# Three tiles through W1 by chunk, b1 copied into the W1 banks, the two passes of n on Pool, and the loads of the filter and W2 reordered

**Profile.** One profiled execution on the slowest core, in us unless ns is written; L12 is line 12 of the kernel. 1 busy time (PEld: TensorE's weight loads), 2 busy tenths in 40 slices (PEclk: granted clock), 3 DMA queues, 4 the chain that ended last, 5 costly groups with the idle time before them and its releaser, 6 DMA issues.

```text
span 1392.5 us, 28416 instructions; the slowest of 8 cores (1379.7 to 1392.5 us)
## 1 busy us (share of the span) xinstructions
PE 1320.3 (95%) x9183; PEld 803.4 (58%) x9183; DVE 1021.3 (73%) x1929; ACT 772.5 (55%) x1151; POOL 499.0 (36%) x313
## 2 busy tenths in 40 slices
PE   3599998999999979999999999999999999999998
PEld 1244444444444656666666666666666666666653
DVE  6545654766763687878888788888887888888874
ACT  2337666356666675555555555555555555555540
POOL 3321111354654014424333343243342533334335
PEclk9889999999999999999999999999999999999999
DMA  9978999438987202322242132321431223213223
GB/s 270 303 260 277 323 321 299 143 107 278 278 249 249 76 17 40 76 54 63 50 104 63 47 67 72 77 63 47 93 75 49 63 57 97 63 46 73 71 56 91
DMA packets 86128, 177.82 MB, mean 128 GB/s; under 512 B 40888, under 2 KB 41032, under 8 KB 85984
## 3 DMA queue, kind: packets, MB, share of 16 engines
q1 hardware_dynamic: 63376, 96.88, 22.0%
q10 hardware_dynamic: 17792, 61.77, 14.6%
q0 software_dynamic: 4816, 17.37, 8.0%
HBM read 124.28 MB, written 42.81 MB: 120 GB/s over the span
## 4 chain that ended last, share of the span: by engine, by line
PE 84%; DMA 8%; SPq 2%; issue 2%; ACT 2%; DVE 1%; ACTq 0%; POOL 0%; DVEq 0%; POOLq 0%
PE bk L648 31%; PE bk L666 15%; PE bk L668 8%; PE bT L668 8%; PE bk L571 6%; PE bk L573 6%; PE bk L631 3%; PE bk L632 3%; DMA q<-fw1t 3%; DMA q<-fw2t 2%; DMA Tz<-scr_T 2%; PE bC L613 2%; SPq L347 2%; DMA scr_T<-stg 1%; PE bT L544 1%
## 5 line engine op out<-in xcount | busy, mean ns | idle before, releaser
L648 PE MATMUL bk<-nTw,q 128*128 128x258 bf16 x4096 | 496.3, 273 | 11.2 <-DVE y L1094 10.7
L830 ACT ACTIVATE tapA<-bk,cb_c,cw_c 128x256 f32<-128x256 f32 x512 | 287.5, 562 | 362.6 <-PE bk L648 345.2
L648 PEld LDWEIGHTS bk<-nTw,q 128*128 128x128 fp8e4 x4096 | 398.9, 98 | 112.4 <-issue 19.3
L666 PE MATMUL bk<-q,n2T 128*128 128x512 fp8e4 x1024 | 388.1, 379 | 1.7 <-DVE n2T L1144 1.6
L1087 DVE SCALAR_TENSOR_TENSOR tapA<-bk,cw_c,tapA 128x256 f32<-128x256 f32 x512 | 241.0, 479 | 150.1 <-ACT tapA L830 148.3
L532 POOL TENSOR_TENSOR qt<-h2a,s2b 128x1024 f32<-128x1024 f32 x64 | 157.2, 2462 | 332.0 <-DVE n2T L1144 180.4
L532 POOL TENSOR_TENSOR qt<-h2b,s2b 128x1024 f32<-128x1024 f32 x64 | 158.3, 2484 | 254.7 <-DVE n2T L1144 160.3
L1094 DVE SCALAR_TENSOR_TENSOR y<-bk,cw_c,tapA 128x256 f32<-128x256 f32 x512 | 221.8, 473 | 0.3
L571 PE MATMUL bk<-W1s,xnT 128*128 128x512 bf16 x512 | 198.6, 388 | 7.2 <-DVE W1s L984 5.4
L573 PE MATMUL bk<-W1s,xnT 128*128 128x512 bf16 x512 | 198.1, 387 | 0.0
L668 PE MATMUL bk<-q,n2T 128*128 128x512 fp8e4 x512 | 194.0, 379 | 0.0
(11 more groups left out here) (106 smaller groups left out, 1324.9 us busy)
## 6 DMA issues: line engine op xcount, KB each, us to landing
stg<-fw2t ACTq DMA_DIRECT2D x40, 512.0 KB, 10.7
xr<-xin SPq DMA_DIRECT2D x33, 512.0 KB, 12.9
scr_r<-rt SPq DMA_DIRECT2D x32, 512.0 KB, 7.3
ro<-scr_r SPq DMA_DIRECT2D x32, 512.0 KB, 3.6
ro<-xin POOLq DMA_DIRECT2D x32, 512.0 KB, 6.0
out<-ro SPq DMA_DIRECT2D x32, 512.0 KB, 2.8
q<-fw1t ACTq DMA_DIRECT2D x31, 512.0 KB, 12.6
q<-fw2t ACTq DMA_DIRECT2D x24, 512.0 KB, 14.9
```

Of the source, the lines that this page charges most:

```text
L648: i = e.matmul(bank[:, 0:258], q1[:, kc * HID + hc * 128:kc * HID + (hc + 1) * 128], nTw[:, o:o + 258], start=(kc == 0), stop=(kc == KC - 1))
L666: e.matmul(b0[:, 0:512], lhs, q2[:, hc * D:hc * D + 512], start=(hc == 0), stop=(hc == HC - 1))
L830: e.activation(tapA[:, (k % 4) * WIN:(k % 4 + 1) * WIN], bank[:, 1:1 + WIN], Act.Identity, bias=cbc[:, hc:hc + 1], scale=cwc[:, hc * 3 + 1 ...
```

**Timings so far.**

| | before |
|---|---|
| time, median of 3 | 1393.63 us |
| time of the profiled execution; its span | 1394.03 us; 1392.5 us |
| spans of the eight cores | 1379.7 to 1392.5 us |
| busy PE; DVE; ACT; POOL | 1320.3; 1021.3; 772.5; 499.0 us |
| DMA share and rate, 140 to 210 us | 0.98 to 1.00, 321 to 322 GB/s |
| PE busy in 210 to 250 us, granted clock | 34.48 of 40 us, 0.96 |
| PE busy in 350 to 450 us | 100.00 of 100 us |

**Computes.**

```python
xn = layernorm(x)                                  # x: 4 x 8192 x 1024, f32
h = xn @ W1 + b1                                   # W1: 1024 x 2048
a, g = split(h, 2, axis=-1)
conv = depthwise_conv15(a * sigmoid(g), softmax(conv_shared_weight))
attn = conv @ W2 + b2                              # W2: 1024 x 1024
def bit_linear(x, w):                              # n = round(x * 127/max|x|) per row
    return act_quant(x) @ weight_quant(w).T        # w to {-1, 0, 1} / scale, scale = 1/mean|w|
ffn = bit_linear(silu(conv3(bit_linear(xn, w1))), w2)   # w1: 4096 x 1024, w2: 1024 x 4096
out = x + attn + ffn
```

**Patch.** Tiles 0 to 2 go through W1 chunk by chunk of the contraction, three tiles to a chunk; the casts of W1 are dealt out anew over three engines. The filter's store and its Toeplitz load move from SyncE's queue to ScalarE's, and W2 is loaded ahead of the stores of n. From tile 3 on b1 is no longer added by matmuls: ScalarE and VectorE copy it into the banks ahead of the W1 matmuls, which accumulate on it. From tile 5 on both passes that make n run on Pool. The sum of |w| moves from tile 17 to 19, and seven buffers instead of four take the late weight loads.

```diff
-SUM_AT = 17
-QU_FROM = 18
+LATE_SLOTS = (1, 2, 5, 3, 6, 7, 0, 1, 2, 3, 7, 0, 1, 2, 3, 0)
+SUM_AT = 19
+QU_FROM = 20
...
-    return r % 4 if r >= 33 else r % RING
+    return LATE_SLOTS[r - 33] if r >= 33 else r % RING
...
 def qu_step(p):
-    return 5 if p in (21, 25, 29, 31) else 4
+    return 4 if p == QU_FROM else 5
 def mu_step(p):
-    return {4: 4, 15: 5}.get(p, 5 + p % 2)
+    return {4: 3, 5: 4, 9: 4, 13: 4, 17: 4}.get(p, 5)
+V_CASTS = ((0, 0), (0, 6), (1, 7))
+A_CASTS = ((0, 1), (0, 3), (0, 5), (0, 7), (1, 1), (1, 3), (1, 5))
+P_CASTS = ((0, 2), (0, 4), (1, 0), (1, 2), (1, 4), (1, 6))
...
+    def cast_wait(e, s, kc):
+        for sem_, casts in ((v_w1, V_CASTS), (a_w1, A_CASTS), (p_w1, P_CASTS)):
+            if (s, kc) in casts:
+                e.wait_ge(sem_, casts.index((s, kc)) + 1)
     def w2_load(e, kc):
-        if kc % 2 == 0:
-            e.wait_ge(v_w1, kc // 2 + 1)
-        else:
-            e.wait_ge(a_w1, kc // 2 + 1)
+        cast_wait(e, 0, kc)
         e.dma_start(out=land[kc], in_=W2_h[kc * 128:(kc + 1) * 128, :]).then_inc(d_w2[kc], 16)
     def sp(e):
         sp_x(e, 0)
         sp_x(e, 1)
-        w1_load(e, 0, 0)
         sp_x(e, 2)
-        for kc in range(2, KC, 2):
+        for kc in range(0, KC, 2):
             w1_load(e, 0, kc)
-        for kc in range(KC - 2):
+        e.wait_ge(p_set, 4)
+        e.dma_start(out=scr_n[120:128, :], in_=zrow[0:8, :]).then_inc(d_z, 16)
+        for kc in range(4):
             w1_load(e, 1, kc)
         sp_x(e, 3)
-        for kc in range(KC - 2, KC):
+        for kc in range(4, KC):
             w1_load(e, 1, kc)
-        e.wait_ge(v_f, 1)
-        e.dma_start(out=scr_T.rearrange("(t c) -> t c", t=128), in_=Zs).then_inc(d_t1, 16)
         sp_x(e, 4)
-        e.wait_ge(p_set, 4)
-        e.dma_start(out=scr_n[120:128, :], in_=zrow[0:8, :]).then_inc(d_z, 16)
+        w2_load(e, 0)
+        w2_load(e, 1)
+        sp_x(e, 5)
+        for kc in range(2, 5):
+            w2_load(e, kc)
         sp_n(e, 0)
         sp_n(e, 1)
-        sp_x(e, 5)
-        for kc in range(4):
+        for kc in range(5, KC):
             w2_load(e, kc)
+        sp_x(e, 6)
         sp_n(e, 2)
-        sp_x(e, 6)
-        e.wait_ge(d_t1, 16)
-        e.dma_start(out=Tz[:, 0:NH * TW - 1],
-                    in_=scr_T[0:128 * (NH * TW - 1)].rearrange("(t c) -> t c", t=128)).then_inc(d_t2, 16)
-        for kc in range(4, KC):
-            w2_load(e, kc)
...
+    def pool_n(e, p):
+        c = (p % 4) * 24
+        e.wait_ge(v_qd, p - 4)
+        e.tensor_scalar(xn[:], xn[:], lnc[:, c + 19:c + 20], MAGIC, Alu.mult, Alu.add).then_inc(p_nr, 1)
+        e.wait_ge(p_nr, p - 4)
+        e.wait_ge(d_n[p % 3], 16 * (p // 3))
+        e.tensor_scalar(nbf[:, (p % 3) * D:(p % 3 + 1) * D], xn[:], -MAGIC, lnc[:, c + 18:c + 19],
+                        Alu.add, Alu.mult).then_inc(p_n, 1)
...
+        for p in range(5, NT):
             if p == QU_FROM:
                 for _, u in clip_units(p):
                     pool_clip(e, u)
             if p + 3 < NT:
                 pool_rstd(e, p + 3)
-            if p + 2 < NT and p >= 5:
+            if p + 2 < NT:
                 pool_xb(e, p + 2)
-            if p > QU_FROM:
-                for _, u in clip_units(p):
-                    pool_clip(e, u)
+            units = clip_units(p) if p > QU_FROM else []
+            for _, u in units[:2]:
+                pool_clip(e, u)
+            if p + 2 < NT:
+                pool_n(e, p + 2)
+            for _, u in units[2:]:
+                pool_clip(e, u)
...
+    def pe_b1_row(e, n):
+        q = B1_ORDER[n]
+        if n:
+            e.wait_ge(a_b1, n)
+        e.matmul(bC[:, 0:512], onesb[32 * q:32 * q + 32, :], brow[32 * q:32 * q + 32, :],
+                 start=True, stop=True, skip_group_check=True).then_inc(t_b1, 1)
+    def pe_w1_chunk(e, p, s, kc):
+        g, a = w1_banks(p, s)
+        if kc == 0:
+            e.wait_ge(a_xT, p + 1)
+            if s == 1:
+                e.wait_ge(v_gl[0], p + 1)
+        if p == 0:
+            cast_wait(e, s, kc)
+        lhs = xnT_of(p)[:, kc * 128:(kc + 1) * 128]
+        w = W1s[:, kc * E2:(kc + 1) * E2]
+        e.matmul(g[:, 0:512], lhs, w[:, D + 512 * s:D + 512 * s + 512], start=(kc == 0), stop=False,
+                 skip_group_check=True)
+        e.matmul(a[:, 0:512], lhs, w[:, 512 * s:512 * s + 512], start=(kc == 0), stop=False,
+                 skip_group_check=True)
+        if kc == KC - 1:
+            pe_bias_half(e, p, s)
+            if 3 * s + p < 4:
+                pe_b1_row(e, 3 * s + p)
...
-                if p >= 3:
-                    e.wait_ge(v_gl[s], p)
-                    e.wait_ge(v_gl[1], p - 2)
-                elif s == 1:
-                    e.wait_ge(v_gl[0], p + 1)
-            if p == 0:
...
-    def pe_bias(e, p):
-
-        e.wait_ge(v_gl[1], p)
-        for b, q in ((0, 2), (1, 0), (2, 3), (3, 1)):
-            i = e.matmul(bk[b][:, 0:512], onesb[32 * q:32 * q + 32, :], brow[32 * q:32 * q + 32, :],
-                         start=(b >= 2), stop=(b < 2), skip_group_check=True)
-        i.then_inc(t_w[0], 1)
-
...
     def pe(e):
         e.wait_ge(d_id, 16)
         pe_tx(e, 0)
-        pe_w1(e, 0, 0, range(0, 5))
         pe_tx(e, 1)
-        pe_w1(e, 0, 0, range(5, KC))
-        pe_bias_half(e, 0, 0)
-        pe_w1(e, 1, 0, range(0, 4))
+        pe_w1_chunk(e, 0, 0, 0)
+        pe_w1_chunk(e, 1, 0, 0)
         pe_tx(e, 2)
-        pe_w1(e, 1, 0, range(4, KC))
-        pe_bias_half(e, 1, 0)
-        pe_w1(e, 2, 0, range(0, KC))
-        pe_bias_half(e, 2, 0)
-        pe_w1(e, 0, 1, range(0, KC))
-        pe_bias_half(e, 0, 1)
-        pe_w1(e, 1, 1, range(0, KC))
-        pe_bias_half(e, 1, 1)
-        pe_tx(e, 3)
-        pe_w1(e, 2, 1, range(0, KC))
-        pe_bias_half(e, 2, 1)
+        pe_w1_chunk(e, 2, 0, 0)
+        for kc in range(1, KC):
+            for p in range(3):
+                pe_w1_chunk(e, p, 0, kc)
+        for kc in range(KC):
+            for p in range(3):
+                pe_w1_chunk(e, p, 1, kc)
+            if kc == KC - 3:
+                pe_tx(e, 3)
         for p in range(3, NT):
-            nx = p + 1 < NT
             if p % 2 == 1 and p >= 5:
                 pe_w2(e, p - 4)
-            if nx:
+            if p > 3 and p + 1 < NT:
                 pe_tx(e, p + 1)
-            if is_conv(p) and p != SUM_AT:
+            if is_conv(p):
                 pe_conv(e, p, 0)
+            pe_w1(e, p, 0, range(0, KC))
+            if p == 3:
+                pe_tx(e, 4)
             if p == SUM_AT:
                 e.wait_ge(v_sp, 1)
-                e.wait_ge(a_cT, 4 * ((SUM_AT - 3) // 2))
+                e.wait_ge(a_xT, SUM_AT + 2)
                 for k3 in range(3):
-                    i = e.matmul(bC[:, 0:2], onesb[:], rsp[:, 2 * k3:2 * k3 + 2], start=(k3 == 0), stop=(k3 == 2))
+                    i = e.matmul(bTf[:, 0:2], onesb[:], rsp[:, 2 * k3:2 * k3 + 2], start=(k3 == 0), stop=(k3 == 2))
                 i.then_inc(t_sc, 1)
-            pe_w1(e, p, 0, range(0, KC))
-            pe_bias(e, p)
-            if p == SUM_AT:
-                e.wait_ge(v_qs, 1)
-                pe_conv(e, p, 0)
...
+    def act_b1_row(e, n):
+        q = B1_ORDER[n]
+        e.wait_ge(t_b1, n + 1)
+        e.activation(b1s[:, 512 * q:512 * (q + 1)], bC[:, 0:512], Act.Copy).then_inc(a_b1, 1)
+    def act_b1_gate(e, p, s):
+        e.wait_ge(a_sg[s if p > 3 else 1], p if p > 3 else s + 1)
+        e.wait_ge(a_b1, 4)
+        e.activation(w1_banks(p, s)[0][:, 0:512], b1s[:, 512 * (2 + s):512 * (3 + s)], Act.Copy).then_inc(a_pg[s], 1)
...
         e.dma_start(out=idb[:], in_=idb_h[:]).then_inc(d_id, 16)
+        e.dma_start(out=fex, in_=csw_h[:]).then_inc(d_c, 16)
+        w1_load(e, 0, 1)
+        w1_load(e, 0, 3)
         e.dma_start(out=rt[:, 512:1026], in_=b1_h[:]).then_inc(d_b1, 16)
-        e.dma_start(out=fex, in_=csw_h[:]).then_inc(d_c, 16)
-        for kc in range(1, KC, 2):
-            w1_load(e, 0, kc)
+        w1_load(e, 0, 5)
+        w1_load(e, 0, 7)
+        act_xT(e, 0)
         e.wait_ge(v_fs, 1)
         e.activation(fex, fex, Act.Exp).then_inc(a_exp, 1)
-        act_w1(e, 0, (1,))
-        act_xT(e, 0)
-        act_w1(e, 0, (3, 5))
         act_xT(e, 1)
-        act_w1(e, 0, (7,))
+        e.wait_ge(d_id, 16)
+        e.activation(sg[:, 0:1], idb[:, 0:1], Act.Sigmoid)
+        act_w1(e, 0)
+        act_w1(e, 1)
+        e.wait_ge(v_f, 1)
+        e.dma_start(out=scr_T.rearrange("(t c) -> t c", t=128), in_=Zs).then_inc(d_t1, 16)
         act_xT(e, 2)
+        act_w1(e, 2)
+        act_w1(e, 3)
         act_sig(e, 0, 0)
+        act_b1_row(e, 0)
+        e.wait_ge(d_t1, 16)
+        e.dma_start(out=Tz[:, 0:NH * TW - 1],
+                    in_=scr_T[0:128 * (NH * TW - 1)].rearrange("(t c) -> t c", t=128)).then_inc(d_t2, 16)
+        act_w1(e, 4)
         act_sig(e, 1, 0)
-        act_w1(e, 1, (1, 3))
+        act_b1_row(e, 1)
         act_sig(e, 2, 0)
```

(197 more changed lines are left out.)

1 line of the change is left out of this document (added).

**Outcome.** The edit cost 0.76% of the run time.

The changed kernel takes 1404.0 us against 1393.2 us on the same chip: slower by 0.76% (ratio 1.0076, 95% interval 1.0055 to 1.0096). The profiled execution took 1404.01 us, with spans of 1390.9 to 1402.4 us.

The account below looks back on a forecast made before the run. Up to the sum at tile 17 TensorE and the DMA engines (about 320 GB/s) bind, then TensorE alone. Gains of up to 20, 10 and most of 5.5 us, gross 35, less 13, save 22: 1372 us, range 1360 to 1385.

Parts of the forecast that it names:

- The wait for the Toeplitz load goes, and up to 20 us are won at the start: Start: the first conv's 15.19 us wait for the Toeplitz load goes; first conv near 52 us, not 72.24; up to 20 us.
- the W1 pass should end near 47 us: Start, tiles 0 to 2: the DMA-paced pass through W1 ends near 47 us instead of 54.
- Four bias matmuls a tile, 0.33 us: TensorE's chain: each of 30 tiles drops four bias matmuls, 0.33 us a tile, 10 us in all.
- The idle time around the sum, 5.5 us, mostly goes: Around the sum of |w|: of 5.5 us idle between 210 and 250 us, most goes.
- Two tiles more of x, n and stored rows ahead of the sum, minus 8 us: Ahead of the later sum of |w|: about 2.5 MB more must pass first, costing 8 us at 320 GB/s.
- ScalarE fuller, 10.9 us against a tile of 11.2: Each tile: with two new bank copies of about 0.6 us ScalarE has 10.9 us of work; TensorE waits for those copies.
- The strongest way to slower: ScalarE paces the tiles at 13 us, and 30 tiles lose 45 us: Tiles: ScalarE's fixed-order work sets about 13 us each; 45 us lost against 20 gained, time 1418; no chance of its own.
- From tile 19 on TensorE alone binds: Kernel before, behind the sum of |w| at tile 17: only TensorE limits the time from tile 19; no size given.

**Why the prediction was wrong.**

The change was forecast to save 22 us (1372 us, with 0.07 for slower by over 2%); it cost some 11 us (ratio 1.0076). The main cause of the outcome lies behind tile 24: from the start of its transposes on TensorE to the first FFN matmul it took 150.1 us on the slowest core instead of 123.3. Two things make up that loss, on that core in about equal parts. The passes that make n were put on Pool between its clips, which closes a ring of waits through ScalarE and VectorE of about 14 us a tile, longer than TensorE's 12: with the DMA transposes issued earlier, moving n behind the clips and nothing else cut this stretch from 135.6 to 121.4 us (135.5 to 135.8 and 119.8 to 121.8 over the eight cores). And the two DMA transposes of the first FFN windows, issued at tiles 24 and 28 among the weight loads, landed in 30.2 and 27.4 us and held those loads back: issued at tiles 18 and 20 they landed in 5.7 us and gave back 14.5 us of the stretch. That part differs by core, from nothing (135.6 us on the core where they landed in 15.6 and 15.8 us) to these 14.5. Before the change the same transposes landed in 21.0 and 6.2 us and TensorE showed no wait. Why the changed kernel no longer absorbs them was not taken apart; the late quantizing has a share, since with only the old schedule of the sum and the quantizing put back the stretch was 133.5 us, at the price of 13.3 us ahead of tile 24.

Point by point:

- *The wait for the Toeplitz load goes, and up to 20 us are won at the start.* The wait went, but the gain did not come. The step that failed is "the W1 pass should end near 47 us": it ended at 66, since VectorE waited 13.5 us for the store of tile 0's n, issued behind five W2 loads, with the last W1 cast behind that wait. The move of W2 ahead of those stores was in the diff, and the sum had no term for who waits for them. With the two stores put ahead the wait was 0.4 us, the first conv started at 51.9 us as forecast, and the first FFN matmul came 14.2 us earlier than in the changed kernel. Even so the 20 us were too many: at tile 6 the lead over the kernel before was 12.4 us, as TensorE waited 6.2 us for Pool's bf16 rows of the next two tiles.
- *Four bias matmuls a tile, 0.33 us.* Right, if a little small: a pair of tiles fell from 24.7 to 23.9 us, 0.42 us a tile.
- *The idle time around the sum, 5.5 us, mostly goes.* It goes, and was sized too small: of the 17.0 us won from tile 6 to tile 24 the bias makes some 7.5 (18 tiles of 0.42 us), and about 9.5 are left for this term. Before, the pairs of tiles from 14 to 20 took 28.5, 29.7 and 25.7 us against 24.7 elsewhere.
- *Two tiles more of x, n and stored rows ahead of the sum, minus 8 us.* Not seen. TensorE waited 0.3 us in all from 100 to 256 us, and with the two stores put ahead the whole gain still reached the first FFN matmul.
- *ScalarE fuller, 10.9 us against a tile of 11.2.* The copies cost 0.605 us, as estimated, but the tile is 12.0 us (half of 23.9), and ScalarE alone does not pace it: it waits 50 us for Pool's clips between 250 and 480 us.
- *The strongest way to slower: ScalarE paces the tiles at 13 us, and 30 tiles lose 45 us.* The nearest to what happened, though its price does not follow from its own numbers (13 against 11.2 us would be 54 us, against the measured 12.0 it is 30). The pace was 14 us, but only from tile 24 on, and what set it was no single engine but the ring through Pool, whose two new passes (1.11 us each) had no term in the sum at all. Slack hid it at first: from 292 us on Pool's tiles were 13.8 to 14.8 us apart, while TensorE kept to 12 us until 315 us.
- *From tile 19 on TensorE alone binds.* True of the kernel before, false of the changed one from tile 24 on. This is the second step that failed, and the one behind the main loss: the sum treated what was hidden behind TensorE as free, with no term for the order on Pool, ScalarE and VectorE or for the two transposes; together they cost 26.8 us there.

With the stores first, the transposes early and n back on VectorE the kernel took 1368.79 us (ratio 0.9851, 0.9827 to 0.9875), 20.9 us below the kernel before on that chip. So a saving of the forecast size exists, and the change as made spends it in three other places. That it comes near the 22 is luck: on the slowest cores the start gives 6.3 us up to tile 6 where 20 were forecast, tiles 6 to 24 give 15.3 us, the last stretch 2.2, which are not the terms of the forecast's sum.

The Trainium skill bears on two of these places. "DMA: Bandwidth & Descriptors", section "Queues, rings and completion order", says that SyncE and ScalarE each own one ring on each DMA engine and that descriptors are consumed in ring order. By that rule the store's descriptors come up only behind those of the W2 loads. The trace agrees in part: the store of tile 0 landed 18.7 us after its issue behind five W2 loads and 15.3 us after it once the stores went first, and of the 12.7 us by which it then landed earlier 9.3 are its earlier issue. The same page of the Trainium skill, section "Latency and other measured facts", gives a DMA transpose 261 GB/s with a non-contiguous middle dimension. Here 272 x 1024 bf16 (557 KB) landed 5.7 us after issue (median of 4.9 and 6.6) where the DMA engines were 0.89 and 0.69 busy meanwhile, which is some 98 GB/s, an estimate over the whole way from issue to landing, and 30 us after issue among the weight loads, while the rate of all traffic fell to 62 to 95 GB/s; the measurement decides.

**What to carry to other kernels.**

When a diff moves a DMA behind others on a queue, look up who waits for its completion and what stands behind that waiter in program order: the price can fall on the engine's next instruction, as on the W1 cast here, and not on the one that waits. When work goes to an engine with free time, follow the ring of waits through all engines once around and compare its length with the bounding engine's period; the place of the work in the engine's order can be worth more than its duration. A ring that is too long shows only once its slack is used up, here four tiles after the quantizing began. And read more than the slowest core: the eight cores run the same program, and a loss that differs among them (here under the transposes) can so be told from one that all of them have (here the ring).

**What the runs showed of the hardware.**

A DMA transpose of 272 x 1024 bf16 landed 4.9 and 6.6 us after issue with the DMA engines 0.89 and 0.69 busy meanwhile (0.37 to 0.67 in the 15 us windows around), and 30.2 us after issue among weight loads, with the busy share at 1.38 to 1.41 and the rate down to 62 and 95 GB/s in two 5 us windows; over the eight cores of that execution the two transposes took 15.6 to 32.0 us. A full DMA share is thus no full rate: the engines showed 396 GB/s at a share of 1.02 a few us later.
